# A segmented LSTM on eight cores: projection in groups of three steps, and another order of gates within a step

## The diff under test

`GROUP` goes from 2 to 3: one projection product covers 216 columns instead of 144, and a step carries 16 of them instead of 24. Since 56 isn't a multiple of 3, one group reaches from the warm steps into the real ones; for it `xr` has one more row, which GpSimd fills with row 0 shifted by one segment. The recurrent products of a step are put in another order: candidate and input gates of both halves come first, forget and output gates of both halves second. ScalarE and VectorE follow: both halves' candidate and input gates, then both halves' forget and output gates; both products of input and candidate, then both scans.

```diff
--- before.py
+++ after.py
@@ -36,7 +36,7 @@
 
 SEGMENTS = 72
 WARM = 56
-GROUP = 2
+GROUP = 3
 
 
 COLS_X = SEGMENTS + 2
@@ -389,7 +389,7 @@
 
 
                 pool.memset(wun[i][:, :, E - 1:E], 1.0).then_inc(pad_set, 1)
-            pool.memset(xr[:, :, :, :, 0:1], 0.0).then_inc(pad_set, 1)
+            pool.memset(xr[:, :, :, 0:LSEG, 0:1], 0.0).then_inc(pad_set, 1)
 
             for j in range(-2, N):
                 if j >= 0:
@@ -853,7 +853,7 @@
     COLS = S * GROUP
     G2 = 2
     assert S * L == T and STEPS % GROUP == 0 and G2 * COLS <= 512 and L % 2 == 0
-    assert WARM <= L and WARM % GROUP == 0
+    assert WARM <= L
 
     with ExitStack() as ctx:
         def sb(name, shape, dt=F32):
@@ -901,6 +901,7 @@
         small_in = sem("small_in")
         small_ready = sem("small_ready")
         zeroed = sem("zeroed")
+        wrap_row = sem("wrap_row")
         gi_psum = [sem("gi_psum0"), sem("gi_psum1")]
         fo_psum = [sem("fo_psum0"), sem("fo_psum1")]
         i_ready = [sem("i_ready0"), sem("i_ready1")]
@@ -942,6 +943,8 @@
             pool.wait_ge(small_ready, 4)
             pool.tensor_copy(wdiff[:], wd1[:].unsqueeze(2).broadcast_to([P, HALVES, P])).then_inc(small_ready, 1)
             pool.wait_ge(small_ready, 5)
+            for part in range(2):
+                pool.tensor_copy(xr[:, part, :, L, 0:S], xr[:, part, :, 0, 1:S + 1]).then_inc(wrap_row, 1)
 
             for t in range(STEPS):
                 for h in range(HALVES):
@@ -976,6 +979,7 @@
                 for h in range(HALVES):
                     act.wait_ge(gi_psum[h], t + 1)
                     gate_gi(h, s, k, S).then_inc(i_ready[h], 1)
+                for h in range(HALVES):
                     act.wait_ge(fo_psum[h], t + 1)
                     gate_fo(h, s, k, S).then_inc(cin[h], 1)
                 for h in range(HALVES):
@@ -1000,74 +1004,65 @@
         def _(pe):
             BLOCKS = [(half, pair, g) for half in range(HALVES) for pair in range(2) for g in range(G2)]
 
-            def x_block(grp, half, pair, g):
+            X_WORK = [(*b, kc, wp, xp) for b in BLOCKS for kc in range(HALVES) for wp, xp in PARTS]
+
+            def x_matmul(grp, half, pair, g, kc, wp, xp):
 
                 s, t0, m = grp % 2, grp * GROUP, half * 4 + pair * 2 + g
-                out = gates(s, half, pair)[:, g, :, :]
-
                 l0, k0 = (t0 + L - WARM, 0) if t0 < WARM else (t0 - WARM, 1)
-                for kc in range(HALVES):
-                    for wp, xp in PARTS:
-
-                        mm = pe.matmul(out, wih[:, wp, kc, m, :],
-                                       xr[:, xp, kc, l0:l0 + GROUP, k0:k0 + S],
-                                       start=(g == 0 and kc == 0 and (wp, xp) == PARTS[0]), stop=False,
-                                       skip_group_check=True)
-                return mm
-
-
-            for half, pair, g in BLOCKS:
-                last = x_block(0, half, pair, g)
-                if g == G2 - 1:
+                return pe.matmul(gates(s, half, pair)[:, g, :, :], wih[:, wp, kc, m, :],
+                                 xr[:, xp, kc, l0:l0 + GROUP, k0:k0 + S],
+                                 start=(g == 0 and kc == 0 and (wp, xp) == PARTS[0]), stop=False,
+                                 skip_group_check=True)
+
+            PER_PAIR = len(X_WORK) // 4
+            for n, work in enumerate(X_WORK):
+                last = x_matmul(0, *work)
+                if n % PER_PAIR == PER_PAIR - 1:
+                    half, pair = work[:2]
                     last.then_inc((gi_psum, fo_psum)[pair][half], 1)
 
             def next_group(t):
 
 
-                if t // GROUP + 1 < N_GROUPS:
-                    k = t % GROUP
-                    for b in BLOCKS[len(BLOCKS) * k // GROUP:len(BLOCKS) * (k + 1) // GROUP]:
-                        x_block(t // GROUP + 1, *b)
+                grp, k = t // GROUP + 1, t % GROUP
+                if grp < N_GROUPS:
+                    if grp * GROUP < WARM < (grp + 1) * GROUP and k == 0:
+                        pe.wait_ge(wrap_row, 2)
+                    for work in X_WORK[len(X_WORK) * k // GROUP:len(X_WORK) * (k + 1) // GROUP]:
+                        x_matmul(grp, *work)
 
             next_group(0)
 
-            EARLY = ((0, 0), (0, 1), (0, 2), (0, 3), (1, 0), (1, 1), (1, 2))
+            GI, FO = (0, 1), (2, 3)
             for t in range(1, STEPS):
                 s, k, par = t // GROUP % 2, t % GROUP, t % 2
 
-                def mm(part, kc, half, m):
-                    return pe.matmul(gates(s, half, m // 2)[:, m % 2, k, :], whh[:, part[0], kc, half * 4 + m, :],
-                                     hop[:, par, part[1], kc, :], start=False, stop=False, skip_group_check=True)
+                def products(parts, kc, half, gates_of):
+                    for part in parts:
+                        for m in gates_of:
+                            last = pe.matmul(gates(s, half, m // 2)[:, m % 2, k, :], whh[:, part[0], kc, half * 4 + m, :],
+                                             hop[:, par, part[1], kc, :], start=False, stop=False, skip_group_check=True)
+                    return last
 
 
                 reach(pe, h1_out[0], t)
-                for part in HIGH:
-                    for half, m in EARLY:
-                        mm(part, 0, half, m)
+                products(HIGH, 0, 0, GI + FO)
+                products(HIGH, 0, 1, GI)
                 reach(pe, h1_out[1], t)
-                for part in HIGH:
-                    for m in range(4):
-                        mm(part, 1, 0, m)
+                products(HIGH, 1, 0, GI)
+                products(HIGH, 1, 1, GI)
                 reach(pe, h2_out[0], t)
-                for half, m in EARLY:
-                    mm(LOW, 0, half, m)
+                products((LOW,), 0, 0, GI)
+                products((LOW,), 0, 1, GI)
                 reach(pe, h2_out[1], t)
-                for m in range(2):
-                    last = mm(LOW, 1, 0, m)
-                last.then_inc(gi_psum[0], 1)
-                for m in range(2, 4):
-                    last = mm(LOW, 1, 0, m)
-                last.then_inc(fo_psum[0], 1)
-                for part in PARTS:
-                    for m in range(2):
-                        last = mm(part, 1, 1, m)
-                last.then_inc(gi_psum[1], 1)
-                for part in PARTS:
-                    mm(part, 0, 1, 3)
-                for part in PARTS:
-                    for m in range(2, 4):
-                        last = mm(part, 1, 1, m)
-                last.then_inc(fo_psum[1], 1)
+                products((LOW,), 1, 0, GI).then_inc(gi_psum[0], 1)
+                products((LOW,), 1, 1, GI).then_inc(gi_psum[1], 1)
+                products(HIGH, 1, 0, FO)
+                products((LOW,), 0, 0, FO)
+                products((LOW,), 1, 0, FO).then_inc(fo_psum[0], 1)
+                products(PARTS, 0, 1, FO)
+                products(PARTS, 1, 1, FO).then_inc(fo_psum[1], 1)
 
                 next_group(t)
 
@@ -1321,7 +1317,7 @@
 
 
 
-        xr_words = sb("xr_words", [P, HALVES * L * COLS_X])
+        xr_words = sb("xr_words", [P, HALVES * (L + 1) * COLS_X])
         keep = {
             "rows": sb("rows", [P, T // P, E]),
             "xr_words": xr_words,
```

## What the kernel has to compute

```python
def _lstm(x, W_ih, W_hh, b_ih, b_hh):
    x_proj = jnp.einsum('btd,gd->btg', x, W_ih) + b_ih + b_hh
    def step(carry, xp):
        h, c = carry
        gates = xp + h @ W_hh.T
        i, f, g, o = jnp.split(gates, 4, axis=-1)
        c = jax.nn.sigmoid(f) * c + jax.nn.sigmoid(i) * jnp.tanh(g)
        h = jax.nn.sigmoid(o) * jnp.tanh(c)
        return ((h, c), h)
    _, hs = jax.lax.scan(step, (h0, c0), jnp.swapaxes(x_proj, 0, 1))
```

## Baseline

| | before |
|---|---|
| time, median of 3 runs | 700.32 us (699.77 to 700.49) |
| the profiled execution's own time | 700.53 us |
| its span on the slowest core | 698.6 us (cores: 693.4 to 698.6) |
| mean granted TensorE clock | 0.956 to 0.962 of full speed |
| the recurrence in the span | about 259 to 645 us |
| PE busy over the span | 618.6 us (89%) |
| weight loads busy | 564.1 us (81%) |
| DVE busy | 497.0 us (71%) |
| ACT busy | 358.3 us (51%) |
| POOL busy | 268.7 us (38%) |

### One profiled run, no edit

The page is one execution under the profiler, slowest core; times in us unless marked ns, Lnnn a source line. Parts: engine busy times, 40 slices in busy tenths (PEclk is TensorE's granted clock), DMA queues, the critical chain, the costliest instruction groups (busy, mean ns, idle before and its releaser), DMA issues. The chain is left out here.

```text
span 698.6 us, 24803 instructions; the slowest of 8 cores (693.4 to 698.6 us)
## 1 busy us (share of the span) xinstructions
PE 618.6 (89%) x10364; PEld 564.1 (81%) x10364; DVE 497.0 (71%) x1587; ACT 358.3 (51%) x1197; POOL 268.7 (38%) x428
## 2 busy tenths in 40 slices
PE   0869999998789949999999999999999999997643
PEld 0758888887677739999999999999999999997213
DVE  3767888887447966676767676777777777777395
ACT  4466887884527963444444444444444444444233
POOL 2476878876815522222222222222222222222270
PEclk9998999999799969999999999999999999999786
DMA  8501111100000000000000000000000000000005
GB/s 184 164 17 31 32 31 32 31 16 2 1 1 0 2 1 2 4 3 3 4 4 3 3 3 3 4 3 3 3 3 3 4 4 3 3 3 2 3 0 136
DMA packets 12114, 13.18 MB, mean 19 GB/s; under 512 B 1624, under 2 KB 11230, under 8 KB 11744
## 3 DMA queue, kind: packets, MB, share of 16 engines
q1 hardware_dynamic: 12000, 11.56, 6.2%
HBM read 9.20 MB, written 2.36 MB: 17 GB/s over the span
## 5 line engine op out<-in xcount | busy, mean ns | idle before, releaser
L1039 PE MATMUL g<-hop,whh 128*128 128x72 f16 x5712 | 206.8, 198 | 1.8 <-DVE hop L1113 1.4
L1012 PE MATMUL g<-xr_words,wih 128*128 128x144 f16 x2880 | 204.9, 228 | 3.2 <-PEq L75 3.2
L1039 PEld LDWEIGHTS g<-hop,whh 128*128 128x128 f16 x5712 | 191.7, 100 | 14.2 <-DVE hop L1113 1.9
L1012 PEld LDWEIGHTS g<-xr_words,wih 128*128 128x128 f16 x2880 | 186.0, 99 | 3.6 <-issue 3.6
L964 ACT ACTIVATE gi<-g 128x144 f32<-128x144 f32 x240 | 70.3, 293 | 144.9 <-PE g L1039 143.8
L1108 DVE TENSOR_TENSOR_SCAN cpair<-fo,cpair 128x144 f32<-128x144 f32 x240 | 109.9, 458 | 10.6 <-ACT fo L967 2.3
L1103 DVE SCALAR_TENSOR_TENSOR cpair<-gi 128x72 f32<-128x72 f32 x240 | 53.3, 222 | 85.9 <-ACT gi L964 85.9
L894 POOL TENSOR_TENSOR hid<-fo,tc 128x72 f32<-128x72 f32 x128 | 49.7, 389 | 153.8 <-ACT tc L972 153.8
L972 ACT ACTIVATE tc<-cpair 128x72 f32<-128x72 f32 x240 | 64.3, 268 | 69.3 <-DVE cpair L1108 69.3
L894 POOL TENSOR_TENSOR warm_h<-fo,tc 128x72 f32<-128x72 f32 x112 | 42.8, 382 | 134.1 <-ACT tc L972 134.1
L1113 DVE SCALAR_TENSOR_TENSOR hop<-fo,tc 128x72 f16<-128x72 f32 x240 | 64.7, 270 | 13.1
(11 more groups left out here) (157 smaller groups left out, 760.5 us busy)
## 6 DMA issues: line engine op xcount, KB each, us to landing
xc<-x SPq DMA_DIRECT2D x16, 256.0 KB, 2.7
out<-done_rows SPq DMA_DIRECT2D x9, 256.0 KB, 4.0
xr_words<-w_hh SPq DMA_DIRECT2D x1, 1024.0 KB
xr_words<-w_ih SPq DMA_DIRECT2D x1, 1024.0 KB
wun_both<-w_spline SPq DMA_DIRECT2D x1, 768.0 KB
rows<-txt SPq DMA_DIRECT2D x2, 256.0 KB, 3.7
ekT_both<-w_ih SPq DMA_DIRECT2D x1, 512.0 KB
squares<-w_qkv SPq DMA_DIRECT2D x1, 384.0 KB, 6.1
```

Source lines behind the costliest of these rows:

```text
L1012: mm = pe.matmul(out, wih[:, wp, kc, m, :], xr[:, xp, kc, l0:l0 + GROUP, k0:k0 + S], start=(g == 0 and kc == 0 and (wp, xp) == PARTS[0]), ...
L1039: return pe.matmul(gates(s, half, m // 2)[:, m % 2, k, :], whh[:, part[0], kc, half * 4 + m, :], hop[:, par, part[1], kc, :], start=False, ...
```

## Expected

The prediction took the gates-cell-hidden-state chain to set the step, with TensorE's work close behind. Its sum was 700.3 - 3.9 (shorter steps) + 1.5 (longer start) = 697.9 us, range 692.5 to 704.0.

## On the chip

The kernel now needs 1.7% less time.

The changed kernel takes 688.63 us (median of 4 runs, 687.97 to 688.84), against 700.32 us for the kernel before on the same chip (median of 3 runs, 699.77 to 700.49): a ratio of 0.983, 95% interval 0.981 to 0.985, or 11.7 us less. On the chips of the experiments some cores were granted less clock than the others, so the numbers of the experiments are the mean span of the cores granted 0.95 to 0.96 of full speed, with the kernel's time beside it where all eight cores had that. By that measure the kernel before has 695.5 us there (696.2 us on the first chip) and the changed one 684.6 us, this on the first chip only. The time of a kernel, on its slowest core, is some 4 us more than this mean. A difference of 1 us between chips shows nothing by itself.

What follows compares the result with a forecast made beforehand.

Steps and rivals of the forecast that it cites:

- the chain's length: In the recurrence, the step falls from 3.16 to 3.13 us; over 118 steps 3.9 us less.
- the first scan's place: On ScalarE, forget and output gates of the first half move 0.19 us later, the distance of two activations.
- TensorE's new order: Input gates stand 26th instead of 31st among the products but wait about 0.1 us, so this gives nothing.
- The distance of the scans: On VectorE, the two cell scans come back to back, their distance falling from 0.62 to about 0.39 us.
- a term that the prediction put at nothing: On VectorE, the second scan's own length; only a 0.46 us scan was named, with no shortening.
- TensorE's work: Recurrent and projection loads per step, about 3.05 us before the change and about 3.03 us after.
- waiting for the low part of the hidden state: The next input gates wait about 0.1 us for it, added to TensorE's 3.03 us for the 3.13 us step.
- the 0.02 us that groups of three save: On TensorE, eight fixed costs of some 2 ns fewer per step, from about 3.05 to about 3.03 us.
- The start: Work ahead of step 1: 72 products of 144 columns become 64 of 216, about 1.5 us more.

## Looking back

### Why the prediction was wrong: the direction held, the gain was five times what was forecast

**The main cause.** The kernel became 11.7 us faster (700.32 to 688.63 us, where 2.4 us less was forecast) because the new order of the gates takes 0.17 us off the chain of a step, from 3.17 to 3.00 us. The chain is the way from a step's first activation through gates, cell and hidden state to the first activation of the next. The new order lets VectorE run the two cell scans back to back, 0.38 us apart instead of 0.62 us, while the first scan comes only 0.11 us later. The grouping is not the cause: with the new order but groups of two, the mean span of the cores at 0.95 to 0.96 of full clock was 685.5 us, against 695.5 us before and 684.6 us with both parts; with groups of three alone it was 697.4 us. With a product put between the scans again in the changed kernel it was 705.0 us, so the scans have to stand back to back. That alone isn't enough: with VectorE's new order alone in the kernel before it was 691.6 us, about a third of the gain. ScalarE's and TensorE's new orders bring the first scan forward again.

**The step that failed: the chain's length.** The prediction let the first scan come 0.19 us later and the scans stand 0.39 us apart, so that the second scan gained 0.03 to 0.04 us and a step took 3.13 us. The traces of the last steps show this instead, with scan 0 and scan 1 for the two halves:

| kernel | first activation to scan 0 | scan 0 to scan 1 | scan 1 to the next first activation | chain |
|---|---|---|---|---|
| before | 0.59 | 0.62 | 1.96 | 3.17 |
| VectorE's order alone | 0.84 | 0.37 | 1.93 | 3.14 |
| ScalarE's and VectorE's order | 0.77 | 0.38 | 1.93 | 3.08 |
| all changed | 0.70 | 0.38 | 1.92 | 3.00 |
| all changed, VectorE's order put back | 0.70 | 0.61 | 1.95 | 3.26 |

The largest error is the first scan's place: it came only 0.11 us later, not 0.19 us. The forget gate did move back on ScalarE, from 0.19 to 0.36 us behind the first activation. But before the change the scan hadn't been waiting for that gate: in one of the last steps the gate ended at 640.17 us, the product of input and candidate on VectorE at 640.23 us, and the scan started at 640.27 us. So 0.06 us of the 0.17 us were slack and cost nothing. This place also needs TensorE's new order, which the prediction said gives nothing. It rightly saw that the first half's input gates come no sooner while the chain is the limit: they stand 1.22 us behind the first recurrent product before and after. But the second half's input gates are handed over after 28 products instead of 39, and ScalarE takes them ahead of the first half's forget gate. Without TensorE's new order that gate stood at 0.44 us, the first scan came 0.18 us later than before the change, and the chain was 3.08 us.

The distance of the scans was forecast nearly right, 0.38 us against 0.39 us: the second starts 0.08 us before the first one's record ends. The Trainium skill (VectorE: DVE Perf Modes, The DRAIN you can't avoid) says that a VectorE instruction otherwise waits until the pipeline is empty, but that one which isn't held starts earlier; the trace shows the latter for the scans. The last 0.03 us are a term that the prediction put at nothing: the second of two scans back to back takes 0.43 us itself instead of 0.46 us, and what follows it starts sooner by that. Why it is shorter stays open. All three errors point the same way: 0.08 + 0.01 + 0.03 us make about the 0.13 us from 3.13 to 3.00 us.

**What set the new step.** The prediction put TensorE's work at 3.03 us and added about 0.1 us of waiting for the low part of the hidden state. The first was too low: with no gap between its loads TensorE takes 3.050 us in the warm steps and 3.089 us in the real ones. With groups of two it takes 3.069 and 3.112 us, where 3.05 us was put; the 0.02 us that groups of three save were forecast right. And the wait is not there while TensorE is the limit: the hidden state is then ready before TensorE comes to it, and the first activation starts 1.04 us after the first recurrent product, against 1.22 us in the last steps, where the wait shows. A wait in a step that the chain sets can't be added to the work of a step that TensorE sets. With a third of the projection's products left out, TensorE waited for the hidden state again and the steps fell to 2.957 and 3.020 us: there the chain is the limit. So TensorE's work hides 0.07 to 0.09 us per step of what the chain gained.

**The sum with the measured terms.** From the first activation of step 1 to that of the last step there are 118 steps. This is how long they took, as the mean over cores of one run; the granted clock in this stretch was 0.99 to 1.00 of full speed on each:

| kernel | 118 steps, us |
|---|---|
| before | 375.0 |
| groups of three alone | 375.0 |
| VectorE's order alone | 371.5 |
| ScalarE's and VectorE's order, groups of two | 366.5 |
| all three orders, groups of two | 364.8 |
| all changed | 362.2 |
| all changed, VectorE's order put back | 383.2 |

On the slowest core of each it was 375.1 us before and 362.2 us after, 12.9 us less or 0.109 us a step, where 0.033 us was forecast. The start grew by 1.2 us there, where 1.5 us was forecast. Together that is 11.7 us less.

### What to carry to other kernels

When instructions on an engine are reordered, ask of each which of its inputs came last before the change: one that arrived with slack can be moved back by the slack for nothing (0.06 us here), while a short instruction between two long ones can hold the second one up by more than its own length (0.62 against 0.38 us here, for a product of 0.21 us). Price a step twice, once by its chain without any filler work and once by the busiest engine without any waits, and take the larger; waits seen in the one state must not be added to the work of the other. Steps at the end of a loop that lack the filler work show the chain's own length directly, here to within 0.02 us for the real steps.

### What the runs showed of the hardware that was not expected

- A scan on VectorE that reads what the product before it wrote started later than one that doesn't: 0.27 us behind its own product's start in the kernel before, but 0.15 us behind the start of a product that it didn't need (with VectorE's order alone changed).
- The second of two scans back to back took 0.43 us instead of 0.46 us. In the middle of the recurrence the product for the hidden state's high part took 234 ns in the mean instead of 270 ns after the change: the first half's was 0.31 us before and 0.23 us after, the second half's 0.23 us in both. Neither cause was tried.
- Equal products take longer in the real steps than in the warm ones while TensorE is the limit: 3.089 against 3.050 us a step with groups of three, 3.112 against 3.069 us with groups of two. The real steps read the moving operand from the second column of `xr` on, the warm ones from the first; whether that is the cause wasn't tried.
- The chain differs between the two as well (3.020 and 2.957 us with less projection). There GpSimd writes the hidden state to its strided place in the real steps and to a small dense tile in the warm ones; this too was not separated.
